# Taking GpSimd's pair of layer 2 fourth instead of fifth on TensorE

### Which function is being tuned?

```python
# e: (1024, 32, 16), one row of 16 from each of 32 tables, by ids
x0 = e; xk = x0; outs = []
for W in (W0, W1, W2):                      # W: (32, H, 64), H = 32, 64, 64
    xk = relu(einsum('bmd,bhd,mhk->bkd', x0, xk, W))
    outs.append(sum(xk, axis=2))
z = concatenate(outs, axis=1)               # (1024, 192)
h = concatenate([z, dense_ctx], axis=1)     # (1024, 208)
h = maximum(h @ W_top1 + b_top1, 0)         # 512
h = maximum(h @ W_top2 + b_top2, 0)         # 256
y = h @ W_top3                              # 1
```

### Which lines change?

The order in which TensorE takes the eight pairs of layer 2 gets (NAT, 3), which is GpSimd's, as its fourth entry, and (SWP, 0) as its fifth. The orders in which VectorE and GpSimd make their pairs, the slots, and the positions i of the small work stay.

```diff
     def l2_order(b):
 
-        return [(NAT, 0), (NAT, 1), (NAT, 2), (SWP, 0), (NAT, 3), (SWP, 1), (SWP, 2), (SWP, 3)]
+        return [(NAT, 0), (NAT, 1), (NAT, 2), (NAT, 3), (SWP, 0), (SWP, 1), (SWP, 2), (SWP, 3)]
```

### Where does the old version spend its time?

How to read it: one execution, slowest core, us unless ns; L and a number is a source line. 1 busy time by engine, 2 the same in 40 slices (tenths; PEclk the granted TensorE clock), 3 DMA queues, 4 the chain that set the end, 5 groups by cost and what they waited for, 6 DMA issues and landing times.

```text
span 645.9 us, 8924 instructions
## 1 busy us (share of the span) xinstructions
PE 598.9 (93%) x3046; PEld 248.2 (38%) x3046; DVE 586.6 (91%) x398; ACT 355.7 (55%) x665; POOL 443.4 (69%) x305
## 2 busy tenths in 40 slices
PE   4377999699999999999999999999999999999988
PEld 3242432233543344433543343433443343434434
DVE  5466999699999999999999999999999999999873
ACT  0155480755747293846657382927666582828361
POOL 5656787488888888487878788787878460706220
PEclk9579899799999999999999999999999999999999
DMA  6699969967898949976897959885998869691000
GB/s 181 144 225 260 213 183 232 259 137 149 210 213 244 213 130 236 269 170 144 245 213 223 212 149 238 251 188 114 252 214 244 179 215 215 206 214 31 1 1 1
DMA packets 60175, 119.82 MB, mean 186 GB/s; under 512 B 15271, under 2 KB 33734, under 8 KB 60054
## 3 DMA queue, kind: packets, MB, share of 16 engines
q1 hardware_dynamic: 49414, 114.69, 72.0%
q0 software_dynamic: 7584, 1.96, 3.5%
q10 hardware_dynamic: 3152, 2.86, 1.6%
HBM read 115.27 MB, written 5.25 MB: 187 GB/s over the span
## 4 chain that ended last, share of the span: by engine, by line
PE 58%; DVE 23%; issue 10%; ACT 4%; another core or an unknown queue 3%; DMA 1%; DVEq 0%; SPq 0%; ACTq 0%
PE acc L968 50%; DVE z_dve L529 14%; DVE z_dve L549 4%; PE psm L1071 2%; PE psm L1079 2%; ACT xq L717 1%; DVE x0b L698 1%; ACT xq L771 1%; PE acc L983 1%; DVE x0b L652 1%; DMA x_rot<-in_tbl_dram 1%; DVE z_dve L642 1%; ACT xs L717 1%; DVE zacc L583 1%
## 5 line engine op out<-in xcount | busy, mean ns | idle before, releaser
L529 DVE TENSOR_TENSOR z_dve<-xq,x0b 128x2048 f32<-128x2048 f32 x179 | 398.7, 2279 | 17.6 <-issue 11.4
L968 PE MATMUL acc<-z_dve,w_cin 128*64 128x512 f32 x1688 | 390.3, 602 | 16.6 <-DVE z_dve L549 8.5
L472 POOL TENSOR_TENSOR z_pool<-x0b,xs 128x2048 f32<-128x2048 f32 x45 | 205.3, 4566 | 96.8 <-ACT xs L717 93.8
L447 POOL DMA_INDIRECT emb<-in_tbl_dram,ids_all x224 | 218.3, 975 | 75.7 <-issue 61.5
L968 PEld LDWEIGHTS acc<-z_dve,w_cin 128*64 128x64 f32 x1688 | 130.4, 138 | 241.5 <-issue 191.0
L754 ACT ACTIVATE xq<-acc 64x512 f32<-64x512 f32 x64 | 36.5, 570 | 130.6 <-PE acc L968 105.5
L549 DVE TENSOR_TENSOR z_dve<-xq,x0b 128x1024 f32<-128x1024 f32 x64 | 76.1, 1216 | 13.3 <-ACT xq L754 10.7
L968 PE MATMUL acc<-z_pool,w_cin 128*64 128x512 f32 x360 | 86.3, 593 | 0.0
L717 ACT ACTIVATE xs<-acc 64x512 f32<-64x512 f32 x124 | 73.4, 592 | 1.7
L771 ACT ACTIVATE xq<-acc 32x512 f32<-32x512 f32 x128 | 72.2, 564 | 1.9
L725 ACT ACTIVATE xq<-acc 32x512 f32<-32x512 f32 x128 | 72.2, 564 | 1.7
(11 more groups left out here) (99 smaller groups left out, 249.5 us busy)
## 6 DMA issues: line engine op xcount, KB each, us to landing
x0b<-x0t SPq DMA_DIRECT2D x120, 512.0 KB
x_rot<-x0t SPq DMA_DIRECT2D x60, 512.0 KB
x_rep<-x0t SPq DMA_DIRECT2D x15, 512.0 KB
x0b<-x0t SPq DMA_DIRECT2D x16, 256.0 KB
emb<-in_tbl_dram,ids_all POOLq DMA_INDIRECT x224
x0t<-emb_t SPq DMA_DIRECT2D x28, 128.0 KB
w_cin<-in_L_rec_W_dram SPq DMA_DIRECT2D x16, 64.0 KB
x_lo<-x0t SPq DMA_DIRECT2D x15, 64.0 KB
```

The costliest lines, as they stand in the source:

```text
L447: nc.gpsimd.indirect_dma_start(out=rows[:, D * f:D * f + D], out_offset=None, in_=tables[f], in_offset=bass.IndirectOffsetOnAxis(ap=ids_al ...
L472: nc.gpsimd.tensor_tensor(z_pool[:, n % ZP_SLOTS, :, :], x0b[b % 2][:, 2 * j:2 * j + 2, :], xs[l - 1][:, :].unsqueeze(1).broadcast_to([P, ...
L529: nc.vector.tensor_tensor(z_dve[:, base % Z_SLOTS, :, :], in0.unsqueeze(1).broadcast_to([P, 2, N]), in1, ALU.mult).then_inc(z_made, 1)
L968: ins = nc.tensor.matmul(acc[l][K * side:K * side + K, :], weights[c], z[:, c, NH * side:NH * side + NH], start=start and c == 0, stop=sto ...
```

### How fast was the old version?

| | before |
|---|---|
| measured, median of 3 | 633.95 us |
| span of the profiled execution | 645.9 us |
| PE (TensorE matmuls) busy | 598.9 us, 93% |
| DVE (VectorE) busy | 586.6 us, 91% |
| POOL (GpSimd) busy | 443.4 us, 69% |
| ACT (ScalarE) busy | 355.7 us, 55% |

### What did the forecast say?

VectorE and TensorE were taken as nearly tied, with TensorE's hole on the path setting the period. Filling it saves 0.54 us per tile with the wait, 2.7 to 3.8 us, taken as 3.1: 630.9 us, range 629.9 to 632.6.

### Did it help?

The kernel needs nearly the same time, 0.34% less.

The changed kernel takes 632.39 us (median of 22 runs, 630.55 to 636.03) against 633.88 us (median of 22, 633.24 to 638.35). The two medians lie 1.5 us apart. The ratio is 0.9966, with a 95% interval from 0.9953 to 0.9979, which is 2.2 us (1.3 to 3.0) of 634: faster, and clear of noise, though the size of the gain is known only to a microsecond or so.

The account below looks back on a forecast made before the run.

Parts of the forecast that it names:

- The size of the hole: Before TensorE's fourth pair in layer 2 of half 0: about 0.54 us lost waiting for VectorE's half products of the swapped pair.
- In how many tiles: 0.54 us gained per tile with VectorE's wait: five seen, tiles 1 and 7 possible; 2.7 to 3.8 us, 3.1 taken.
- Who ends VectorE's wait: VectorE's 1.03 us wait ends with ScalarE's swapped spread, though the row names TensorE; it shrinks to about 0.5 us.
- the hole is on the path that sets the period: Sum, copy, spread and VectorE follow the fourth pair, all 0.54 us sooner; TensorE's run through half 1 moves equally.
- GpSimd in time: Layer 2 of half 0: GpSimd's pair is ready at 305.05 us, a microsecond before TensorE would be free at 306.05.
- strongest rival: GpSimd's pair a microsecond or so late in first tile and crowded stretches: about 634.9 us; no separate chance given.
- Half 1: No hole is seen in half 1, and nothing was expected there.

### Why was the prediction right, and where its sum was off?

The prediction said 630.9 us (629.9 to 632.6), most likely faster. The kernel took 632.39 us for 633.88, ratio 0.9966: on the side named, and inside the range by 0.2 us at its upper end. Of the 3.1 us forecast 2.2 were gained by the ratio, 1.5 between the medians. The mechanism was right; the sum had two faults, one on either side, and that they partly cancel is luck.

**The main cause.** TensorE had a hole of about half a microsecond ahead of its fourth pair in layer 2 of half 0, since VectorE's first swapped pair was made only then. GpSimd's pair was ready and fills it. The work behind it comes 0.55 us sooner, and a tile takes 70.65 us instead of 71.20, in the seven tiles that have the summing of the tile before: 3.85 us. With GpSimd relieved of three gathers ahead of its pair in tile 2, the changed kernel took 630.10 us, ratio 0.9937 (0.9922 to 0.9953), which is that whole sum. As it stands it gains less, since in tile 2 GpSimd's pair, now wanted sooner, is late, which cost 1.55 and 2.8 us in the two executions that were profiled.

**The size of the hole: right.** It was given as 0.54 us from the distance between starts. VectorE's wait fell from 1.03 to 0.48 us, as forecast, and the period by 0.55.

**In how many tiles: counted too low.** The prediction saw VectorE's wait in five tiles, thought that tiles 1 and 7 might have it too, and took 3.1 us out of 2.7 to 3.8. The five are tiles 1 to 5, and tiles 6 and 7 showed the same wait, of 1.00 and 0.99 us, put down to "issue". All seven gained, so this term was 3.85 us.

**Who ends VectorE's wait: right.** The prediction read the 1.03 us not as a wait for TensorE, which the row named, but for ScalarE's spread, behind the copy of the sum. With the order of before and the sum one pair sooner, the wait was gone; with the new order and the sum one pair later, it was 2.20 us.

**That the hole is on the path that sets the period: right, but there are two paths, and both had to move.** One goes from the sum over ScalarE to VectorE, the other through TensorE's unbroken run to the end of layer 1 in half 1 and from there over ScalarE to VectorE. Moving only the sum took away the whole 1.03 us wait and shortened the period by only 0.44 us (630.87 us). Filling the hole but leaving the sum late lengthened the period to 71.99 us (638.92 us, ratio 1.0079). The change shortens both paths by the same half microsecond: the sum starts 3.49 us after the third pair in place of 4.03, and layer 1 of half 1 ends 26.65 us after it in place of 27.19.

The Trainium skill, in "Perfetto Trace Analysis", section "Optimization Strategy", advises finding the gaps on the engine in question and the semaphore that each waits on, and checking the source for the dataflow. The 1.03 us wait, whose row named the wrong releaser, is a case where only the source, and then the two runs with the sum moved, gave the answer.

**GpSimd in time: this step failed, in tile 2.** The prediction checked GpSimd's pair in tile 3 only, where it is a microsecond early, and named lateness as its strongest rival, for the first tile and crowded stretches, by "a microsecond or so". It was late in tile 2, and that cost 1.55 us in one profile (72.20 us from tile 1 to 2) and, together with a late pair of layer 1 just before it, 2.8 us in another (73.44 us). In half 1 of tile 1 and half 0 of tile 2 GpSimd has eight gathers between its last product of layer 1 and its product of layer 2, from tile 3 on only six, and it ran from 143.08 to 216.44 us, 73.36 us, without waiting for anyone. That is the missing term: 3.85 us less 1.55 to 2.8 leaves 1.0 to 2.3 us, for 1.5 to 2.2 measured. The two profiles are of a fast and a slow execution; what a typical one loses was not traced. Taken fifth, the same pair had 2.25 us of cover in tile 2, and moving the gathers on the kernel before changed nothing (ratio 1.0001). An estimate from the traces splits the 1.5 us that TensorE waited in the first profile: 0.3 because GpSimd would have been late for the fourth place in the kernel before too, 0.5 because tile 1 is now done sooner, and 0.7 because GpSimd took 73.36 us where it had taken 72.68, with gathers that happened to be slower. The rival's mechanism was real; its price was 1.55 to 2.8 us of the 3.85 and not all of it, since it acts in one tile out of seven.

The Trainium skill, in "Perfetto Trace Analysis", section "Identifying the Most-Contended Engine", takes the engine with the highest occupancy, the time spent executing, as the one to work on first. By that measure this trace does not point at GpSimd: it is busy 70% of the span, VectorE 93%, and even from 143.08 to 221.00 us, the stretch in which it came to be late, it is busy 67.7 us of 77.9, VectorE 77.1. What names it is that it waited for nobody in that stretch, while TensorE then stood still for it.

**Half 1: right.** No gain or loss was forecast there. VectorE's wait of 0.28 us in layer 2 of half 1 is the same before and after, and the 0.55 us by which the period fell is accounted for in half 0.

### What carries over to other kernels?

When a consumer takes work from two producers in a fixed order, the order is worth a look wherever it stands still for one while the other's piece lies ready; but the slack that the later place gave has to be checked in every stage, most of all where that producer's side work is densest, and not in one typical tile. Work that hangs on the position in the order (here a small sum whose result another engine waits for) moves with the swap, and can be worth more than the hole. Where two paths are nearly tied, a change pays only as far as it shortens both.

### What was not expected of the hardware?

The changed kernel's times spread more than those of before: 630.55 to 633.91 us in 20 of 22 runs, against 633.24 to 634.81 in 20 of 22. With the gathers moved six runs lie within 629.39 to 630.91. One profile shows a way in which this comes about: GpSimd waited 1.28 us for a load, and since it had no slack, 2.8 us were lost in place of 1.55. It is not the whole of it: the spans of the two profiles are 2.1 us apart, of which 1.2 us lie between tiles 1 and 2 and 0.8 us ahead of tile 0's row of eight products, which starts at 77.36 us in one and 78.19 in the other. What moves that start was not looked into. Single gathers, 0.94 us as a rule, also took 1.42 and 1.47 us in these tiles; what slows them stays open.
